# Reordering the prologue of a fused cross-attention kernel

## The diff under test

- Loads: SyncE no longer loads the first 128 tokens; ScalarE's queue does, ahead of the query weights. SyncE loads the constants, the context of batch 0 in the order of use, mask 0, the value weights, then the rows of ones (8 pieces in a row where there were 89), then the context of batch 1. The tile of ones lies in the second batch's `q_pass1` buffer.
- Of batch 0's 24 relocations, ScalarE's queue issues 4.
- Tokens of batches 2 to 15: their transposes and query products move from ahead of batch 0's first fill to between its last fills. ScalarE also copies the unrounded query (`qfull`, two slots in the output tile), and GpSimd subtracts (`query_lo`), where VectorE did it out of PSUM. ScalarE, not VectorE, copies their transposes.
- The marks of batch 0 are made on VectorE. GpSimd makes `q_pass1` of batch 0.
- ScalarE's second set of token statistics and its Exp warm-up stand behind the keys of batch 0. Six matmuls on the ones come first on TensorE; nothing reads what they write.
- Batch 0's two value products stand ahead of the first fill, and the 26 fills are divided otherwise.

```diff
 def wide_uses():
-    uses = [("turn", 0), ("T", 0, 0), ("Q", 0), ("K", 0, 0), ("T", 0, 1), ("K", 0, 1), ("turn", 1)]
+    uses = [("turn", 0), ("T", 0, 0), ("Q", 0), ("K", 0, 0), ("T", 0, 1), ("K", 0, 1), ("V", 0, 0), ("V", 0, 1)]
+    uses += [("T", 1, 0), ("K", 1, 0), ("T", 1, 1), ("K", 1, 1), ("turn", 1)]
     uses += [("Q", 1 + g) for g in range(NG)]
-    uses += [("V", 0, 0), ("V", 0, 1), ("T", 1, 0), ("K", 1, 0), ("T", 1, 1), ("K", 1, 1), ("V", 1, 0)]
+    uses += [("V", 1, 0)]
     for b in range(B):
         for i in range(6):
             uses += [("tile", b, 2 * i), ("tile", b, 2 * i + 1)]
...
-        many = sb("many_ones", [89, NG * SKP // 89])
+        qfull = ou[:, 0:4, :, :, :].rearrange("p t k r q -> p (t k r q)").rearrange("p (i c) -> p i c", i=2)
+        many = q1[1][0:8, 0:NG * SKP // 8].bitcast(F32)
...
-            sp.dma_start(xall[:, 0, :], x_rows[0:P, :]).then_inc(x_landed[0], 16)
             sp.dma_start(cst[:, :], io["constants"]).then_inc(const_landed, 16)
-            load_ctx(0)
+            sp.dma_start(ctxb[:, 0, 0:2, :, :].rearrange("p c j d -> p (c j) d"),
+                         io["ctx"][0][0:1024, :].rearrange("(t p) d -> p t d", p=P)).then_inc(ctx_landed[0][0], 16)
             sp.dma_start(wk[:, :], io["Wk"]).then_inc(wk_landed, 16)
             sp.dma_start(bk[:, :], io["bk"].rearrange("(p a) -> p a", a=1)).then_inc(wk_landed, 16)
+            sp.dma_start(ctxb[:, 0, 2, :, :],
+                         io["ctx"][0][1024:1536, :].rearrange("(t p) d -> p t d", p=P)).then_inc(ctx_landed[0][1], 16)
+            sp.dma_start(ctail[:, 0, :], io["ctx"][0][1536:SK, :]).then_inc(ctx_landed[0][1], 16)
             load_mask(0)
             sp.dma_start(wv[:, :], io["Wv"]).then_inc(wv_landed, 16)
-            load_ctx(1)
             sp.wait_ge(many_ready, 1)
             for k in range(2):
                 for r in range(2):
                     row = kst[k][KS + r:KS + r + 1, :, :].rearrange("p g c -> p (g c)")
-                    sp.dma_start(row.rearrange("p (a c) -> p a c", a=89).bitcast(F32), many[:, :]).then_inc(ones_landed, 16)
-            relocate_half(0, 0)
+                    sp.dma_start(row.rearrange("p (a c) -> p a c", a=8).bitcast(F32), many[:, :]).then_inc(ones_landed, 16)
+            load_ctx(1)
+            sp.wait_ge(khi_ready, 1)
+            relocate(0, 0, 0)
+            await_read(sp, ("K", 0, 0))
+            relocate(0, 0, 1)
             relocate_half(0, 1)
             load_mask(1)
             load_ctx(2)
...
                 pool.wait_ge(mark_ready, b + 1)
                 pool.tensor_copy(a2[b % 2][:, :], a1[b % 2][0:SQ, :]).then_inc(mark2_ready, 1)
-            marks(0)
-            marks2(0)
+            def query_lo(g):
+                pool.wait_ge(qfull_ready, g + 1)
+                pool.tensor_tensor(qr[64:96, g, P:TOK], qfull[64:96, g % 2, 0:TOK - P], qr[64:96, g, P:TOK], ALU.subtract).then_inc(qlo_ready, 1)
+
             pool.wait_ge(const_landed, 16)
             pool.wait_ge(qr_ready, 1)
+            spread(q1[0], 0, q1_ready)
+            marks2(0)
             spread(q2[0], 0, q2_ready)
+            pool.wait_ge(ones_landed, 64)
             spread(q1[1], 1, q1_ready)
             marks(1)
             spread(q2[1], 1, q2_ready)
             marks2(1)
-            pool.wait_ge(qr_ready, 1 + NG)
+            pool.wait_ge(q2_ready, 2)
+            pool.wait_ge(mark2_ready, 2)
+            for g in range(NG):
+                query_lo(g)
+            pool.wait_ge(qlo_ready, NG)
             for b in range(B - 2):
                 pool.wait_ge(unit_done, FILLS * (b + 1))
...
         @block.scalar
...
+            act.dma_start(xall[:, 0, :], x_rows[0:P, :]).then_inc(x_landed[0], 16)
             act.dma_start(wq[:, :], io["Wq"]).then_inc(wq_landed, 16)
             with nc.allow_non_contiguous_dma(reason="a bias of 128 values"):
                 for r in range(3):
-                    act.dma_start(bqr[32 * r:32 * r + 32, :], io["bq"].rearrange("(g c) -> c g", c=32)).then_inc(wq_landed, 16)
+                    act.dma_start(bqr[32 * r:32 * r + 32, :], io["bq"].rearrange("(g c) -> c g", c=32)).then_inc(bq_landed, 16)
             act.dma_start(xall[:, 1:NTT, :], x_rows[P:TOK, :].rearrange("(t p) d -> p t d", p=P)).then_inc(x_landed[1], 16)
+            act.wait_ge(many_ready, 1)
+            nc.scalar.activation(warm[:, 0:1], ones[:, :], ACT.Sqrt)
             act.wait_ge(const_landed, 16)
-            nc.scalar.activation(warm[:, 0:1], eps, ACT.Sqrt)
-            for part, cols in enumerate((slice(0, 1), slice(1, NTT))):
+
+            def token_std(part):
+                cols = (slice(0, 1), slice(1, NTT))[part]
                 act.wait_ge(var_ready, part + 1)
                 nc.scalar.activation(rstd[:, cols], bag[:, cols, 1], ACT.Sqrt, bias=eps).then_inc(std_ready, 1)
-            nc.scalar.activation(warm[:, 1:2], eps, ACT.Exp)
             def copy_ctxT(b, half):
                 use = ("T", b, half)
...
                 if part == 0:
                     for g in range(NG):
                         op = nc.scalar.activation(qr[0:KS, g, 0:P].bitcast(F32R), bank(use)[0:KS, P * g:P * g + P], ACT.Identity, bias=bqr[:, g:g + 1])
+                    op.then_inc(qhi_ready, 1)
                 else:
+
                     g = part - 1
-                    op = nc.scalar.activation(qr[0:KS, g, P:TOK].bitcast(F32R), bank(use)[0:KS, 0:TOK - P], ACT.Identity, bias=bqr[:, g:g + 1])
-                op.then_inc(qhi_ready, 1)
-
+                    nc.scalar.activation(qr[0:KS, g, P:TOK].bitcast(F32R), bank(use)[0:KS, 0:TOK - P], ACT.Identity, bias=bqr[:, g:g + 1])
+                    if g >= 2:
+                        act.wait_ge(qlo_ready, g - 1)
+                    nc.scalar.activation(qfull[64:96, g % 2, 0:TOK - P], bank(use)[64:96, 0:TOK - P], ACT.Identity, bias=bqr[64:96, g:g + 1]).then_inc(qfull_ready, 1)
+                    act.wait_ge(qfull_ready, g + 1)
+                    act.sem_inc(read_of(use), 1)
+
+            def copy_xnT():
+                use = ("turn", 1)
+                await_filled(act, use)
+                nc.scalar.activation(xnT[:, P:TOK], bank(use)[:, 0:TOK - P], ACT.Copy).then_inc(read_of(use), 1)
+
+            token_std(0)
             copy_ctxT(0, 0)
             act.wait_ge(bq_scaled, 1)
             query_hi(0)
             act.wait_ge(wk_landed, 32)
             key_hi(0, 0)
             copy_ctxT(0, 1)
+            act.wait_ge(khi_ready, 1)
+            for g in range(NG):
+                act.dma_start(kst[0][64:96, g, 0:1024].bitcast(F32), st_hi[32 * g:32 * g + 32, 0:1024].bitcast(F32)).then_inc(reloc_landed[0], 16)
             key_hi(0, 1)
-            for g in range(NG):
-                query_hi(1 + g)
+            token_std(1)
+            nc.scalar.activation(warm[:, 1:2], eps, ACT.Exp)
             copy_values(0, 0)
             copy_values(0, 1)
             copy_ctxT(1, 0)
-            mark_sum(0)
             key_hi(1, 0)
             copy_ctxT(1, 1)
             key_hi(1, 1)
+            copy_xnT()
+            mark_sum(0)
+            for g in range(NG):
+                query_hi(1 + g)
             copy_values(1, 0)
             def step(b, i):
...
                 await_turn(pe, use)
...
             def fill(b, f):
                 n = FILLS * b + f
-                if f == 0 and b == 0:
-                    pe.wait_ge(q1_first, 1)
-                if f == 0 and b > 0:
-                    pe.wait_ge(q1_ready, b)
+                if f == 0:
+                    pe.wait_ge(q1_ready, b + 1)
                 if f in (0, 2 * NJ):
                     pe.wait_ge(reloc_landed[f // (2 * NJ)], RELOC * (b + 1))
                 if n >= 3:
...
                 else:
                     values(b + ahead, half)
+            pe.wait_ge(many_ready, 1)
+            for _ in range(6):
+                nc.tensor.matmul(s1[0][:, :], many[:, 0:P], many[:, 0:512], start=True, stop=True)
             pe.wait_ge(const_landed, 16)
             turn_tokens(0)
             turn_context(0, 0)
...
             keys(0, 0)
             turn_context(0, 1)
             keys(0, 1)
-            turn_tokens(1)
-            for g in range(NG):
-                query(1 + g)
             pe.wait_ge(wv_landed, 16)
+            values(0, 0)
+            values(0, 1)
             pe.wait_ge(ones_ready, 2)
             pe.wait_ge(ones_landed, 64)
             fills = iter(range(FILLS))
...
                 for _ in range(n):
                     fill(0, next(fills))
-            values(0, 0)
             first_fills(3)
-            values(0, 1)
-            first_fills(4)
             turn_context(1, 0)
-            first_fills(4)
+            first_fills(3)
             keys(1, 0)
-            first_fills(4)
+            first_fills(3)
             turn_context(1, 1)
-            first_fills(4)
+            first_fills(3)
             keys(1, 1)
-            first_fills(4)
+            first_fills(3)
+            turn_tokens(1)
```

(67 more changed lines are left out.)

## What the kernel has to compute

```
x = x + cross_attention(layernorm(x), ctx, ctx, mask, ...)  # x: 16 x 64 x 128, ctx: 16 x 1601 x 128, 16 heads of 8
x = x + self_attention(layernorm(x), ...)
x = x + mixture_of_experts(layernorm(x), ...)

def cross_attention(query, key_, value, mask, ...):
    q, k, v = heads(query, Wq, bq), heads(key_, Wk, bk), heads(value, Wv, bv)
    scores = einsum('bhqd,bhkd->bhqk', q, k) / sqrt(8)
    scores = where(mask > 0, scores, -10000.0)              # mask: 16 x 64 x 1601, int32
    attn = softmax(scores)
    return concat_heads(einsum('bhqk,bhkd->bhqd', attn, v)) @ Wo + bo
```

## Baseline

| | |
|---|---|
| time, median of 3 runs | 752.06 us (751.78 to 752.41) |
| the profiled execution | 749.38 us, span 747.6 us |
| PE busy | 656.9 us (88%) |
| DVE busy | 418.3 us (56%) |
| ACT busy | 397.3 us (53%) |
| POOL busy | 228.9 us (31%) |

### Profiler output for the unedited kernel

The page is one execution under the profiler, slowest core; times in us unless marked ns, Lnnn a source line. Parts: engine busy times, 40 slices in busy tenths (PEclk is TensorE's granted clock), DMA queues, the critical chain, the costliest instruction groups (busy, mean ns, idle before and its releaser), DMA issues. The chain is left out here.

```text
span 747.6 us, 17151 instructions
## 1 busy us (share of the span) xinstructions
PE 656.9 (88%) x6557; PEld 506.8 (68%) x6557; DVE 418.3 (56%) x1500; ACT 397.3 (53%) x534; POOL 228.9 (31%) x202
## 2 busy tenths in 40 slices
PE   4686989989898998989989898998997876999997
PEld 2355776767667666676767667676775464798987
DVE  3685757557575665757557575665806466321112
ACT  2241665656566575655656566565662474625340
POOL 6351333343433335333333533343007023111110
PEclk9795999999999999999999999999998898999999
DMA  7653546545564654546545565534142000001011
GB/s 177 142 127 77 133 113 163 135 99 130 125 149 123 138 137 106 142 115 158 143 98 134 118 151 130 133 94 107 30 129 62 1 1 14 1 29 57 28 42 29
DMA packets 61484, 75.22 MB, mean 101 GB/s; under 512 B 9808, under 2 KB 45896, under 8 KB 61384
## 3 DMA queue, kind: packets, MB, share of 16 engines
q1 hardware_dynamic: 59896, 73.27, 40.7%
q10 hardware_dynamic: 1488, 0.53, 0.3%
HBM read 33.59 MB, written 0.52 MB: 46 GB/s over the span
## 5 line engine op out<-in xcount | busy, mean ns | idle before, releaser
L730 DVE CUSTOM_DVE_ANT_0 masked_scores_junk<-scores_rows,mark_pass 128x512 bf16<-128x512 f32 (+1 forms) x512 | 268.2, 572 | 156.6 <-PE scores_rows L533 155.9
L406 ACT ACTIVATE probs<-wide 128x1024 f32<-128x1024 f32 (+1 forms) x208 | 211.4, 1021 | 177.3 <-PE wide L549 152.7
L549 PE MATMUL wide<-q_pass,key_stack 98*128 98x256 f32 (+1 forms) x832 | 146.0, 299 | 37.4 <-ACT values L392 13.9
L533 PE MATMUL scores_rows<-key_stack,q_pass 96*128 96x512 f32 (+1 forms) x512 | 165.1, 409 | 9.2 <-DVE chunk_max L730 8.6
L549 PEld LDWEIGHTS wide<-q_pass,key_stack 98*128 98x128 f32 (+1 forms) x832 | 116.6, 187 | 74.4 <-issue 69.3
L322 POOL TENSOR_SCALAR mark_pass<-mask_raw 128x1601 bf16<-128x1601 int32 x16 | 89.9, 5618 | 193.7 <-DMA mask_raw<-in_mask_BxSxS_if 193.7
L313 POOL TENSOR_TENSOR q_pass<-q_roles,constants 96x256 fp32r<-96x256 f32 x124 | 71.9, 608 | 137.1 <-PE wide L549 124.6
L582 PE MATMUL out_acc<-probs,values 128*32 128x128 f32 (+1 forms) x3328 | 113.3, 277 | 0.3 <-ACT probs L406 0.3
L533 PEld LDWEIGHTS scores_rows<-key_stack,q_pass 96*128 96x128 f32 x512 | 79.7, 193 | 38.9 <-DVE chunk_max L730 19.4
L582 PEld LDWEIGHTS out_acc<-probs,values 128*32 128x32 f32 (+1 forms) x3328 | 85.7, 110 | 29.6 <-issue 26.4
L1369 ACT ACTIVATE hidden<-moe_bank,b_cols 128x512 f32<-128x512 f32 x64 | 41.3, 689 | 49.8 <-PE moe_bank L1405 48.6
(11 more groups left out here) (168 smaller groups left out, 590.6 us busy)
## 6 DMA issues: line engine op xcount, KB each, us to landing
key_stack<-keys_hi SPq DMA_DIRECT2D x128, 128.0 KB, 2.4
mask_raw<-in_mask_BxSxS_if SPq DMA_DIRECT2D x32, 400.2 KB, 6.5
key_stack<-keys_hi SPq DMA_DIRECT2D x128, 72.1 KB, 2.1
context<-in_ctx SPq DMA_DIRECT2D x16, 512.0 KB, 4.8
key_stack<-keys_lo SPq DMA_DIRECT2D x64, 128.0 KB, 2.4
key_stack<-keys_lo SPq DMA_DIRECT2D x64, 72.1 KB, 2.1
context<-in_ctx SPq DMA_DIRECT2D x16, 256.0 KB
w<-in_L_ffn_w SPq DMA_DIRECT2D x16, 256.0 KB, 3.0
```

The lines of the kernel that those rows point to most:

```text
L406: nc.scalar.activation(probs[0:r, n % 3, :], bank(use)[0:r, :], ACT.Exp).then_inc(read_of(use), 1)
L533: last = nc.tensor.matmul(s1[n % 3][:, w * i:w * i + w], q1[b % 2][0:KS, P * j:P * j + P], kst[b % 2][0:KS, j // 2, 512 * c:512 * c + w], ...
L549: last = nc.tensor.matmul(s2[0:r, 256 * g:256 * g + 256], kst[b % 2][p0:p1, g, P * t:P * t + r], q2[b % 2][p0:p1, 256 * g:256 * g + 256], ...
L730: op = nc.vector.tensor_tensor_reduce(out=sjunk[:, n % 3, at:at + w], in0=s1[n % 3][:, at:at + w], in1=a1[b % 2][:, 512 * c:512 * c + w], ...
```

## On the chip

New time over old: 0.9919, so faster.

The changed kernel takes 746.11 us (median of 4, 745.13 to 747.56), the kernel before 752.23 us beside it: ratio 0.9919, 95% interval 0.9899 to 0.9939. It is faster by about 6 us, where 12.5 were forecast. The profiled execution took 747.56 us, with a span of 745.7.

What follows compares the result with a forecast made beforehand. The prologue's chain from key rounding through mask 1, GpSimd, ScalarE's third query and batch 1's values was to bound the second pass: 13.5, 27.3, 33.4, 46, then 56.6 us, 12.5 earlier, shifting everything behind it: 739.5 us, range 734 to 745.

Steps and rivals of the forecast that it cites:

- the query products held up the first fill: Prologue: later batches' query products no longer delay batch 0's first fill, so neither fills nor row maxima set the end.
- The step that failed: Start of the prologue: with second statistics and a table load moved back, ScalarE rounds the first keys at 13.5, not 19.10.
- rounding: First term of the prologue: end of rounding the first keys on ScalarE, estimated at 13.5 us instead of 19.10.
- SyncE's issues from the rounding's end up to mask 1: After the rounding: four fewer relocations at about 0.63 us each make 12.7 instead of 15.2; mask 1 issued near 27.3.
- landing of mask 1: Between mask 1's issue and GpSimd's work on it: 6.1 us as before, so GpSimd starts near 33.4.
- GpSimd and ScalarE: From GpSimd's start near 33.4: marks, spread, copy, subtraction, then ScalarE's third query; batch 1's values start near 46.
- values to second pass: End of the prologue: 11.7 us before, about 10.7 with one fill left instead of three, reaching 56.6.
- The chain that was forecast: Prologue: rounding, SyncE's issues, mask 1, GpSimd, ScalarE's third query and batch 1's values set the second pass near 56.6.
- first subtraction: GpSimd, after marks, spread and copy: the new subtraction of 32x896 costs 2.03 us, and ScalarE's third query waits for it.
- the forecast's 56.6: End of the prologue: batch 0's second pass starts near 56.6 us instead of 69.07, 12.5 us earlier.
- The other side: Prologue: mask 1 no earlier, GpSimd's passes twice as long; second pass at 76.2, 7.1 us later, time 759.2; slower 0.03.

## Looking back

### Why the forecast had the direction right and the size wrong

**The main cause of the gain.** The query products of batches 2 to 15 no longer stand ahead of batch 0's first fill (a piece of its first pass over the scores), and their low parts no longer pass through VectorE. Put alone into the kernel before, these two parts, with the order of TensorE and ScalarE that goes with them, started batch 0's second pass, which ends the prologue, at 63.68 us, where the whole change started it at 63.47 and the kernel before at 69.07; their time was 745.48 us, ratio 0.9933. By the traces the order alone does little: with VectorE still copying the transposes and subtracting out of PSUM between the row maxima that it takes, the first fill started at 30.11 instead of 40.43, but the second pass only at 68.05. The times don't tell these two apart: the order alone took 746.78 us, ratio 0.9949 (0.9919 to 0.9979, against 0.9910 to 0.9955 for both parts). That the query products held up the first fill was forecast, and it was right.

**The step that failed.** The forecast let the first keys be rounded at 13.5 us instead of 19.10, because ScalarE's second statistics and a table load moved out of the way. They did: ScalarE then stood idle for 9.03 us, waiting for TensorE. But the keys were rounded at 19.16, because the change also put six matmuls ahead of everything on TensorE, 1.80 to 12.41 us, while the normed tokens were ready at 8.66. The forecast's sum had no term for them. Without them the rounding came at 14.97 and the second pass at 59.56, 3.9 us earlier; the time was 743.30 us, whose interval overlaps that of the whole change, so this rests on the traces. The reason given was too small as well. In the kernel before TensorE had transposed the first context at 11.35 us and ScalarE copied it at 14.10, so a free ScalarE alone brings at most 2.75 of the 5.6 us that were forecast:

```profile
9.43 1.92 PE L497 MATMUL wide<-constants,context 128*128 128x128 f32 x8
```

**The size of the miss, term by term.** The second pass was forecast at 56.6 and came at 63.47, 6.9 later: rounding +5.7; SyncE's issues from the rounding's end up to mask 1, the mask of batch 1, +1.9 (34.83 - 20.27 = 14.56 for 12.7); landing of mask 1 +0.2 (6.3 for 6.1); GpSimd and ScalarE +0.2 (53.99 - 41.17 = 12.8 for 12.6); values to second pass -1.2 (9.5 for 10.7). The first is the failed step; the second is a price that didn't hold. SyncE's issues were priced by rows where SyncE issues alone: its first eight relocations had taken 5.03 us, and took 6.9 (20.30 to 27.18) where ScalarE's queue issued four from 20.30 to 23.90. Why the last of SyncE's eight were slow too, when ScalarE had finished, isn't shown.

**The chain that was forecast.** Mask 1, GpSimd's marks, spread, copy and first subtraction (8.17 us for four, 2.04 each; 2.03 forecast), ScalarE's third query, the values: it ended as described, with ScalarE waiting 1.91 us for GpSimd. From GpSimd's start to the values it took 12.8 us in the three kernels where ScalarE waited so, the changed one, the one with the two parts alone and the one with batch 1's context moved (41.17 to 53.99, 41.35 to 54.16, 37.13 to 49.96). But it is not the only limit. With the six matmuls gone and the first fill at 30 us, mask 1 issued 7.9 us earlier gave nothing: the fills and query copies set the end, and GpSimd waited 5.40 us for ScalarE.

**What lay behind the failed step.** Two more things keep the forecast's 56.6 out of reach. With the six matmuls gone alone, ScalarE no longer waited for GpSimd: the first fill, at 27.20 us after a wait of 4.23 for a relocation, and what follows it set the end. VectorE's copies into mark_rhs, constants that only a later matmul reads, took 4.58 us when made early, beside GpSimd's memset, and 1.08 when made later with GpSimd idle; with them moved as well, the keys were rounded at 12.98. One of the early copies began at 3.9 us and took 3.59, to just behind the end, at 7.26, of a memset of 2.95 us; with GpSimd idle each took 0.41. The Trainium skill, "SBUF — State Buffer", section "SBUF: two separate sides", says that VectorE and GpSimd share a pair of SBUF ports, which one instruction (on VectorE one in a two-port mode) holds to its end while the other is blocked. The trace agrees with such a block; whether these copies run in that mode isn't shown.

Then the relocations of these keys took 7.3 us to land, for the context of batch 1 had been issued ahead of them, and the first fill stayed at 29.97. With that context issued behind them, SyncE's relocations landed in 3.7 us, the first fill started at 23.79 and the kernel took 740.09 us. The Trainium skill, "DMA: Bandwidth & Descriptors", section "Queues, rings and completion order", says that each DMA engine takes a queue's descriptors in the order of issue. That run agrees, but ScalarE's four, on another queue, gained as well (7.4 to 4.1 us), so the order within one queue is not all of it. That 740.09 lies near the forecast 739.5 is in part luck: by the trace the second pass started only at 59.34, for mask 1 had become the limit again, and in the profiled executions 2.15 us of the lead over the kernel without the six matmuls alone came from the self-attention stage, which neither change touches. No run reached 56.6.

**The other side.** The forecast's way to a slower kernel, GpSimd's passes twice as long and mask 1 no earlier than now, was half right: GpSimd began on mask 1 at 41.17 us against 41.56 before the change. But its passes kept their length (5.63, 2.32 and 1.51 us).

### What to carry to other kernels

Before a start-up step is brought forward, list what each engine does ahead of it in the new order, work that feeds nothing included: an engine that was freed only waits for the next one in line. Work taken off the path to a first result should also leave the engine that makes that result; the order alone gave 1.0 of 5.6 us here, by the traces. Loads that aren't needed yet belong behind the small transfers that the path waits for, and the next limit has to be worked out anew after each step: here each of three showed only when the one before it was gone.

### What the runs showed of the hardware that was not expected

Matmuls on eight partitions did not make TensorE faster here for what came after. In the changed kernel it ran them from 1.80 to 12.41 us, and yet the first three records of the key products, from 16.02 us, came 0.85 us apart. Without them such records came 0.85 us apart from 12.45 on and then 0.43 apart, from 13.85 on; with the copies into mark_rhs late as well, 0.43 apart from 11.44 on (TensorE had started at 8.80 and at 7.20). 0.85 and 0.43 us are a ratio of two, that of 1.2 and 2.4 GHz, though the granted-clock column reads 1.00 in the changed kernel up to 20 us: in this prologue the durations have to be read, not the column.

A lead of the prologue is not always carried to the end. The self-attention stage, which the change doesn't touch, took 70.4 to 70.9 us in the profiled executions of four kernels (the kernel before, 70.7) and 73.0 to 73.5 in four others (the changed kernel, 73.5). The windows of that stage, of the changed kernel and then of the kernel with batch 1's context moved (columns: window, length, busy time of PE, PEld, DVE, ACT and POOL with instructions, granted clock, DMA share, GB/s), and in each a stretch of 6 us at the same distance of 42 us from its start:

```profile
559.57:633.11 73.54, 54.26 (x326) 39.51 (x326) 46.62 (x146) 32.42 (x101) 26.00 (x24) 0.86 0.08 20
...
601.57:607.57 6.00, 5.06 (x32) 4.54 (x32) 2.89 (x7) 3.90 (x19) 2.55 (x3) 0.72 0.00 0
```

```profile
554.97:625.88 70.91, 52.80 (x326) 37.65 (x326) 45.82 (x146) 32.42 (x101) 26.03 (x24) 0.88 0.08 21
...
596.97:602.97 6.00, 5.31 (x48) 4.19 (x46) 3.67 (x8) 4.84 (x23) 2.83 (x3) 1.00 0.00 0
```

In that stretch TensorE was granted a clock of 0.72 in the first and left 32 matmul records, 1.00 and 48 records in the second. So it was in all eight kernels: 0.72 in the four with the long stage, 1.00 in the four with the short one. Other stretches of the stage differ in both directions (its first 6 us had 0.91 in the first and 0.73 in the second, the next 6 us 0.52 and 0.70), so that the clock there makes the stage longer is likely but not shown, and what decides it was not tested. The 2.8 us that the stage took longer than before, and 1.2 in the attention loop ahead of it, less 0.3 behind it, are why the profiled span fell by only 1.9 us (747.6 to 745.7) for a lead of 5.6, while the medians differ by 6.
